# Splitting the later layers' weights in slots 5 and 8 of a preparing body instead of slot 17

**Profiler page.** How to read it: one execution, slowest core, us unless ns; L and a number is a source line. 1 busy time by engine, 2 the same in 40 slices (tenths; PEclk the granted TensorE clock), 3 DMA queues, 4 the chain that set the end, 5 groups by cost and what they waited for, 6 DMA issues and landing times.

```text
span 1695.7 us, 37710 instructions
## 1 busy us (share of the span) xinstructions
PE 1436.2 (85%) x14591; PEld 650.1 (38%) x14591; DVE 1286.4 (76%) x2628; ACT 1036.8 (61%) x2087; POOL 478.1 (28%) x335
## 2 busy tenths in 40 slices
PE   2388988988988889888888888888888878779997
PEld 1122323322322433424433334334333332249887
DVE  7488788788887787787787877877878768437775
ACT  2257776776677657566576565666755656525553
POOL 4514543453411100212114022121140121125554
PEclk8589999999999999999999999999999999889999
DMA  5423444343223333332233233322332331147771
GB/s 160 125 63 116 137 115 120 104 102 111 76 72 93 89 87 99 105 99 76 67 93 95 59 96 92 93 69 77 96 88 59 82 74 37 41 156 241 267 265 61
DMA packets 119094, 176.20 MB, mean 104 GB/s; under 512 B 25505, under 2 KB 85511, under 8 KB 114312
## 3 DMA queue, kind: packets, MB, share of 16 engines
q1 hardware_dynamic: 110992, 158.89, 32.8%
q0 software_dynamic: 5888, 14.24, 2.6%
q10 hardware_dynamic: 2048, 0.83, 0.2%
HBM read 102.72 MB, written 51.18 MB: 91 GB/s over the span
## 4 chain that ended last, share of the span: by engine, by line
PE 48%; DVE 31%; issue 6%; ACT 6%; DMA 4%; POOL 3%; SPq 1%; POOLq 0%; DVEq 0%; ACTq 0%
DVE negmax L1094 18%; PE psM L415 11%; PE psO L671 9%; PE psS L694 7%; PE psK L415 6%; ACT probs L942 4%; PE psK L725 4%; PE psS L415 4%; DVE V L1208 2%; DMA recipB<-recip_scratch 2%; PE psK L625 2%; PE psM L760 2%; DVE xn L1066 1%; DVE parts L1188 1%; DVE mrows L1195 1%
## 5 line engine op out<-in xcount | busy, mean ns | idle before, releaser
L1094 DVE TENSOR_REDUCE negmax<-psS 128x1 f32<-128x512 f32 (+3 forms) x1536 | 869.5, 613 | 225.9 <-PE psS L694 118.4
L942 ACT ACTIVATE probs<-psK 128x512 f32<-128x512 f32 (+3 forms) x1536 | 754.3, 545 | 375.4 <-PE psK L725 219.0
L671 PE MATMUL psO<-probs,V 128*32 128x256 f32 (+1 forms) x5632 | 442.8, 386 | 25.9 <-ACT U L934 20.4
L694 PE MATMUL psS<-stack 48*128 48x512 f16 (+3 forms) x1536 | 284.1, 366 | 110.2 <-DVE negmax L1094 105.9
L725 PE MATMUL psK<-stack 50*128 50x512 f16 (+3 forms) x1536 | 277.1, 357 | 17.8 <-DMA stack<-mrows 8.9
L694 PEld LDWEIGHTS psS<-stack 48*128 48x128 f16 x1536 | 74.4, 93 | 432.9 <-DVE negmax L1094 356.3
L671 PEld LDWEIGHTS psO<-probs,V 128*32 128x32 f32 x5632 | 113.8, 109 | 214.2 <-issue 131.1
L1364 POOL TENSOR_TENSOR shared<-packed,recipB 128x1024 f32<-128x1024 f32 x8 | 18.9, 2357 | 380.2 <-DMA recipB<-recip_scratch 380.2
L725 PEld LDWEIGHTS psK<-stack 50*128 50x128 f16 x1536 | 76.8, 95 | 46.9 <-ACT probs L942 19.0
L1338 POOL TENSOR_TENSOR rstd<-lnt,minus_half 128x4 f32<-128x4 f32 x24 | 24.7, 1027 | 238.2 <-DVE lnt L1058 238.2
L1444 POOL DMA_INDIRECT out_dram<-stack,put_to x32 | 76.7, 2397 | 17.9 <-issue 9.1
(11 more groups left out here) (180 smaller groups left out, 1945.1 us busy)
## 6 DMA issues: line engine op xcount, KB each, us to landing
spare<-in_L_ffn_w_dram SPq DMA_DIRECT2D x32, 1024.0 KB, 6.2
parts_scratch<-parts SPq DMA_DIRECT2D x192, 128.0 KB
stack<-parts_scratch SPq DMA_DIRECT2D x96, 256.0 KB, 5.1
stack<-parts_scratch SPq DMA_DIRECT2D x96, 128.0 KB, 3.6
packed<-U SPq DMA_DIRECT2D x192, 64.0 KB
recipB<-recip_scratch SPq DMA_DIRECT2D x48, 256.0 KB
shared<-shared SPq DMA_DIRECT2D x48, 128.0 KB, 2.0
probs<-back_scratch POOLq DMA_DIRECT2D x16, 258.0 KB, 3.1
```

Of the source, the lines that this page charges most:

```text
L671: mm = nc.tensor.matmul(psO[32 * i:32 * i + 32, q0:q1], v_of(par)[:, kt, 2 * g + i % 2 + PAIRS * (i // 2), :], probs[:, (unit + i % 2) % P ...
L694: mm = nc.tensor.matmul(psS[:, banks[hh], 0:n], stack_of(par, 0)[rows, hp, qt * P:(qt + 1) * P], stack_of(par, 1)[rows, hp, 0:n], start=Tr ...
L942: nc.scalar.activation(probs[:, t % P_RING, i, q0:T], psK[:, S_BANKS[t][i], q0:T], ACT.Exp, scale=SM_SCALE / (1 if b.kind == "A" else WSCA ...
L1094: nc.vector.tensor_reduce(negmax[:, g % 2, at:at + 1], psS[:, S_BANKS[u // 2][j], 0:n], AX_X, ALU.max, negate=True).then_inc(s["max_done"], 1)
```

**Old kernel.**

- median of 3 runs: 1700.45 us (1697.6 to 1704.43)
- span of the profiled execution: 1695.7 us
- TensorE matmul busy: 1436.2 us (85%)
- VectorE busy: 1286.4 us (76%)
- ScalarE busy: 1036.8 us (61%)
- GpSimd busy: 478.1 us (28%)
- chain that ended last: TensorE 48%, VectorE 31%, issue 6%, ScalarE 6%

**Task.**

```python
x = x + attn(layernorm(x), W_qkv, b_qkv, W_out, b_out)          # 16 heads of 16, rope
h = layernorm(x)
y = heads(softmax(causal(q(h) @ k(h).T)) @ v(h))                # Wq, Wk, Wv
y = y + heads(softmax(qc(h) @ kc(ctx).T) @ vc(ctx))             # Wcq, Wck, Wcv
x = x + y @ Wp + bp
x = x + moe(layernorm(x), Wg, w1, w2)                           # top-1 of 16 experts, capacity 256
```

**Patch.** ScalarE's four casts are moved from slot 17 to slot 5 of the second preparing body, and VectorE's scaling of the biases and its four low halves from slot 17 to slot 8 of it. The instructions stay the same.

```diff
@@ ScalarE
-                    if b.n == -1 and t == 17:
+                    if b.n == -1 and t == 5:
                         act.wait_ge(w_in, 16 * 9)
                         for dst, src in to_split[1][0:4]:
                             nc.scalar.mul(dst, src, WSCALE).then_inc(w_hi, 1)
@@ VectorE
-                    if b.n == -1 and t == 17:
+                    if b.n == -1 and t == 8:

                         nc.vector.tensor_scalar(bias_qk[:, 2:6, :], bias_qk[:, 2:6, :], WSCALE, None, ALU.mult)
                         for o in range(4):
                             split_low(to_split[1][o], to_split[1][4 + o], o + 2)
```

**Predicted.** VectorE's wait for ScalarE's late high halves was taken as the bound; of 15.7 us at the maxima, about 10 us would reach the first exponent scores and last, so 1700.45 minus 10 is about 1690 us, range 1684 to 1697 us.

**Outcome.** Faster: a run takes 0.58% less time than it did.

The kernel takes 1692.59 us (median of 20 runs, 1683.11 to 1701.08), against 1702.43 us for the kernel before in 20 runs beside it (1693.64 to 1709.99). The ratio is 0.9942, with a 95% interval of 0.9924 to 0.996, so about 9.9 us are gone. The profiled execution, one of these 20 (1692.0 us), has a span of 1690.1 us. Ratios, here and in the experiments, leave out executions more than 1.5% above the fastest of the same kernel: one of ten with the casts in slot 12, and two of eight with rope's low parts on VectorE, of which one, at 1702.49 us, is the profiled one.

A forecast was written before the change was run, and what follows sets the result against it.

The forecast's parts named there:

- The casts fit in ScalarE's idle 6.19 us and delay nothing: Second preparing body: the high halves move into ScalarE's 6.19 us idle stretch before 47.30 us, their raw weights having landed.
- The maxima start near 58.8 us: Second preparing body, VectorE: the first sequence's maxima can start near 58.8 us instead of 74.54 us, 15.7 us earlier.
- Slot 8 for the low halves: Second preparing body, VectorE: the low halves start near 51.2 us in its idle stretch, at the risk of colliding with GpSimd.
- feared collision: At slot 8 low halves stretch GpSimd's rope work, ending at 1706 us; slower by over 0.5% had a chance of 0.03.
- GpSimd gets 3 us back: Rope on GpSimd, slowed by the low halves before: an estimated 3 us returns, so the last rope cast starts near 75.5 us.
- Only about 10 of 15.7 us reach the first exponent scores, since rope and ScalarE's order hold the row: ScalarE's maxima row follows its last rope cast, near 76.2 us, 11 us earlier; first exponent scores about 10 us earlier.
- The stores ahead of the row's transfer cost 1 us: Sync queue: stores of the last rope parts stand right ahead of the maxima row's transfers, priced at 1 us.
- The gain lasts to the end: After the first exponent scores, bodies follow one another through semaphores alone, so the gain of about 10 us should last.
- The rival of a collision: Zeros experiment: gain comes from GpSimd no longer slowed by low halves; scores near 82 us, ratio 0.994; no chance given.

**Why the prediction was right, and where its terms were off.**

**The main cause.** ScalarE takes its instructions in order. Before, its four casts of the later weights stood behind rope's copies, so the first ended at about 66.4 us; VectorE sat idle for 15.25 us waiting for it and then needed 8.2 us for the low halves, and only then, at 74.54 us, did the first maxima start. With the casts in a gap of ScalarE at 40.93 us the maxima start at 59.46 us and the first exponent scores at 81.83 instead of 92.59 us, 10.76 us earlier. With only the casts moved these were 59.36 us and 81.89 us, the same; nothing but ScalarE's order is needed. The kernel went from 1702.43 to 1692.59 us, a ratio of 0.9942 [0.9924, 0.996].

The Trainium skill, page "PSUM — Partial Sum Buffer", section "Engine vs sequencer instructions", calls the queues of ScalarE, VectorE and GpSimd strict FIFO. The trace before the change agrees: the last of the nine transfers that the casts wait for was sent for at 14.51 us and landed some 7.1 us later, and the casts still ran only at 65.78 us, right behind a copy of rope that had to wait for GpSimd.

**Step by step.**

- *The casts fit in ScalarE's idle 6.19 us and delay nothing.* Right: they ended at 44.39 us, and the copy behind them started at 47.21 us (47.30 before).
- *The maxima start near 58.8 us.* Measured 59.46 us; 15.1 us earlier rather than 15.7. TensorE's first scores themselves came at 59.04 instead of 58.35 us; the projections ahead of them ran at a mean granted clock of 0.63 between 51.2 and 58.3 us, against 0.78 before.
- *Slot 8 for the low halves.* Treated as part of the move, with a collision at slot 8 as the risk. The slot has no effect: between slots 8 and 17 of that body VectorE has no other instruction, so its order is unchanged. The low halves start early because the casts do. The feared collision, which was to end at 1706 us, hardly came: they ended at 55.11 us, and only rope's first product ran beside them, in 1.53 instead of 1.27 us.
- *GpSimd gets 3 us back.* Right: rope's last cast came at 75.42 us (estimated 75.5; 78.45 before). The low halves themselves also shrank, from 8.20 to 4.33 us, which was not in the sum.
- *Only about 10 of 15.7 us reach the first exponent scores, since rope and ScalarE's order hold the row.* Right: 10.76 us. With the casts in slot 12, so that the low halves collided with rope as before, the maxima started 6.35 us later than after the change, but rope's last cast came 2.99 us and the scores only 2.74 us later (each counted from rope's first product). With four subtractions of rope moved from GpSimd to VectorE the scores came 1.39 us earlier. Rope is the new limit. It holds the scores by two ways that end at the same moment: the row was ready at 76.52 us, and GpSimd's last subtraction, whose stores stand ahead of the row's transfer, ended at 76.51 us.
- *The stores ahead of the row's transfer cost 1 us.* Too small, and priced from no row: the row was ready at 76.52 us and its transfer issued at 78.97 us, 2.45 us. The sum still held, by luck, because of a reserve that it did not count: before the change the transfer was not what TensorE waited for (no idle time ahead of its first exponent scores at 92.59 us), while after it TensorE waited 1.16 us for it. From ScalarE's part of the row to the scores it took 5.88 us instead of 5.23, a net loss of 0.65 us.
- *The gain lasts to the end.* Borne out by the medians, 9.84 us apart, within an interval of 6.8 to 12.9 us (0.4% to 0.76% of 1702.43). Between the first exponent scores and the first copy of an attention's output it shrank from 10.76 to 9.0 us (105.0 against 114.0 us), while TensorE's granted clock rose later, which was not foreseen and whose cause is open (last section).

**The rival of a collision.** That the gain was GpSimd freed from the low halves, and not the casts' place, is ruled out from two sides. With the casts left in slot 17 and zeros filled in for the low halves, rope was as quick as after the change, but the scores gained only 4.69 us of 10.67 us (each counted from rope's first product). With the casts in slot 12 and the collision present, they gained 7.93 us. The collision is real and costs rope 3 us; it counts only once the maxima are early enough for rope to be the limit.

The Trainium skill, page "SBUF — State Buffer", section "Who interferes with whom", says that a VectorE instruction with two inputs in SBUF contends with a GpSimd instruction that reads SBUF, and that one with at most one SBUF input does not, outside VectorE's two-port modes. The traces agree: beside the low halves (two SBUF inputs) a rope sum took 3.19 us, beside the maxima (one input, in PSUM) and beside the zero fills 1.26 us.

**What to carry to other kernels.**

When an engine waits long at one point, look at what stands ahead of the releasing instruction in the releaser's own order: preparation whose data has long arrived belongs into an earlier gap of that engine, and moving the waiting side in the program does nothing if nothing stands between. Then follow the chain past the moved work before counting the gain: here 15 us at the first consumer became under 11 us, as rope and a shared queue were next. An overlap that stretches both engines need not be the limit; price it by taking it away alone.

**What the runs showed of the hardware that was not expected.**

TensorE's granted clock rose later, after the first exponent scores, in the traces in which TensorE sat idle just ahead of them. These are stretches of 2 us of the kernel after and of the run with rope's low parts on VectorE (busy time of PE, PEld, DVE, ACT, POOL with instruction counts, then the granted clock, DMA share and GB/s):

```profile
82.00:84.00 2.00, 2.00 (x10) 1.20 (x9) 0.00 (x0) 1.09 (x2) 0.00 (x0) 0.50 0.19 66
...
88.00:90.00 2.00, 2.00 (x11) 1.41 (x10) 1.49 (x4) 0.59 (x2) 0.00 (x0) 0.50 0.00 0
90.00:92.00 2.00, 2.00 (x23) 0.47 (x20) 0.54 (x1) 0.32 (x1) 0.00 (x0) 0.84 0.00 0
```

```profile
82.00:84.00 2.00, 2.00 (x16) 1.38 (x16) 0.00 (x0) 1.09 (x2) 0.00 (x0) 0.77 0.00 0
84.00:86.00 2.00, 1.11 (x8) 0.20 (x6) 1.68 (x4) 1.38 (x3) 0.00 (x0) 1.00 0.00 0
```

The first exponent scores are at 81.83 and 81.56 us, nearly the same. After the change, with 1.16 us of waiting ahead of them, TensorE stays at 1.2 GHz (0.50) until the stretch from 90 us; without that wait the mean is 0.77 in the stretch from 82 us, and 2.4 GHz (1.00) is granted in the one from 84 us. The same split shows in all six traces: the second group of 12 projections for V took 2.74 us where TensorE had waited for the row (after, casts alone in slot 5, casts in slot 12) and 1.48 us where it had not (before, zeros for the low halves, rope's low parts on VectorE). The late rise cost 1.26 us in that group alone, a part of what shrank the lead from 10.76 us at the scores to 9.0 us at the first copy of an attention's output.

That the wait causes the late rise is not shown, and the same traces hold a rival. Some 30 us earlier, in the projections of the second preparing body, the clock had risen late in the same three traces, and there no wait of TensorE sets them apart, nor the place of the casts, which is early with rope's low parts on VectorE too: 18 matmuls took 5.46, 5.34 and 5.52 us in them and 4.31, 4.56 and 4.46 us in the other three. Timeline rows of the kernel before and of the one with the casts in slot 12:

```profile
53.73 4.31 PE L415 MATMUL psK<-xT,shared 128*128 128x512 f16 x18
```

```profile
54.97 5.52 PE L415 MATMUL psK<-xT,shared 128*128 128x512 f16 x18
```

Until its casts at 58.35 us the latter has the instructions of the kernel before in the same order. So the clock rises at different times in executions of the same instructions, and the split behind the scores may be that difference and not the wait. Its cause stays open.

Executions of one kernel also differ by more than the change gains: the 20 after it lie between 1683.11 and 1701.08 us. From the first to the last copy of an attention's output it was 1349.6 us in the trace after the change and 1356.5 us with the casts alone, the same instructions. The profiled spans, 1695.7 us before, 1690.1 us after and 1695.4 us with the casts alone, would not have shown 10 us; the start of the first exponent scores, 92.59, 81.83 and 81.89 us, did.
